# Values and gate with features on the partitions, the step weight inside the exponent, and the last sequence moved ahead in the tail

## What was changed

The projections of z come with features on the partitions, two products of 256 columns for a sequence, and x with tokens on the partitions as before but for both halves of a sequence at once. ScalarE copies x without a factor; the factor gx, which stood on the values, goes as its logarithm into the bias of the exponent (pA), and the ratio on the diagonal becomes a difference. The value product gives y with features on the partitions, so that it feeds the output projection directly: the transposes and the copy yT go. The sum of squares is a product with a column of ones on TensorE; ScalarE adds epsilon, which GpSimd did. The steps end one earlier, and the last step's work is written into the tail: the norms of sequences 6 and 7 go ahead of the scatter of sequence 5 on GpSimd, the weights of the shared expert are split elsewhere, x1Tb gets a second buffer, and TensorE gets groups of products whose results nothing reads (hold_clock).

```diff
...
             def rms_rows(b):
-                pool.wait_ge(s_ssq, 2 * b + 2)
-                if b > 0:
-                    pool.wait_ge(s_x1p, 2 * b)
-                gp.tensor_tensor(rms[:, :], ssq[:, :], epsr[:, :], ALU.add).then_inc(s_rm, 1)
                 pool.wait_ge(s_rm, 2 * b + 1)
...
             steps(step)
+            rms_rows(NSEQ - 2)
+            ln_rows(NSEQ - 2)
             rms_rows(NSEQ - 1)
             ln_rows(NSEQ - 1)
+            route_rows(NSEQ - 3)
             route_rows(NSEQ - 2)
+            route_rows(NSEQ - 1)
+            low_part(NSEQ - 2)
             low_part(NSEQ - 1)
-            route_rows(NSEQ - 1)
...
             ac.activation(dta[:, :, :], dta[:, :, :], ACT.Ln, bias=1.0).then_inc(s_abs, 1)
-            ac.activation(spare[:, :], expA[:, 0:1], ACT.Sin, scale=0.0).then_inc(s_A, 1)
             act.wait_ge(s_rw, 64)
...
                 ac.mul(wout[:, c, :], wout[:, c, :], vecs[:, 8 + c:9 + c]).then_inc(s_wo, 1)
+            act.wait_ge(s_nA, 3)
+            ac.activation(lnG[:, :, :], gx[:, :, :], ACT.Ln).then_inc(s_lnG, 1)
             act.wait_ge(s_cT, 1)
             ac.copy(cumR[:, :], cumT).then_inc(s_cumR, 1)
+            ac.activation(spare[:, :], expA[:, 0:1], ACT.Sin, scale=0.0).then_inc(s_A, 1)
             act.wait_ge(s_Aneg, 2)
...
-            def gate(b, j):
-                act.wait_ge(s_zx, 2 * b + j + 1)
-                if not isinstance(b, int) or b > 0:
-                    act.wait_ge(s_sz, 2 * b + j - 1)
-                ac.activation(th[:, j, :], Zb[:, 0:DI], ACT.Tanh, scale=0.5).then_inc(s_th, 1)
+            def tanh_z(b):
+                act.wait_ge(s_zx, 2 * b + 1)
+                if b > 0:
+                    act.wait_ge(s_sz, b)
+                ac.activation(th[:, :, :].rearrange("p c t -> p (c t)"), Zb, ACT.Tanh, scale=0.5).then_inc(s_th, 1)
+
+            def keep_x(b):
+                act.wait_ge(s_zx, 2 * b + 2)
+                if b > 1:
+                    act.wait_ge(s_pv, b - 1)
+                ring = 2 * (b % 2)
+                ac.copy(xs[:, ring:ring + 2, :].rearrange("p j f -> p (j f)"), Zb).then_inc(s_xs, 1)
             def exponentials(b):
...
                     act.wait_ge(s_P, b)
+                else:
+                    act.wait_ge(s_rat, 2)
                 for h in range(H):
...
+            def add_eps(b):
+                act.wait_ge(s_ssq, b + 1)
+                if b > 0:
+                    act.wait_ge(s_x1p, 2 * b)
+                ac.activation(rms[:, :], ssqP, ACT.Identity, bias=epsr[:, 0:1]).then_inc(s_rm, 1)
+
             def squares(b):
                 act.wait_ge(s_yg, b + 1)
-                if not isinstance(b, int) or b > 0:
-                    act.wait_ge(s_rm, 2 * b)
-                for j in range(2):
-                    ac.activation(sq[:, :], yg[:, j, :], ACT.Square, scale=DI ** -0.5, accum_out=ssq[:, j:j + 1]).then_inc(s_ssq, 1)
-                    act.wait_ge(s_ssq, 2 * b + j + 1)
-
-            def copy_yT(b):
-                act.wait_ge(s_yT, b + 1)
-                ac.copy(yT[:, :, :, :].rearrange("p j c t -> p (j c t)"), Mb).then_inc(s_yTc, 1)
+                if b > 0:
+                    act.wait_ge(s_ssq, b)
+                ac.activation(sq[:, :, :], yg[:, :, :], ACT.Square, scale=DI ** -0.5).then_inc(s_sq, 1)
             def copy_x1T(b):
                 act.wait_ge(s_x1T, b + 1)
-                if not isinstance(b, int) or b > 0:
-                    act.wait_ge(s_x1l, b)
-                ac.copy(x1Tb[:, :], Mb[:, 0:L]).then_inc(s_x1Tb, 1)
+                if b > 1:
+                    act.wait_ge(s_x1l, b - 1)
+                if b > 1:
+                    act.wait_ge(s_lg, b - 1)
+                ac.copy(x1Tb[:, b % 2, :], Mb[:, 0:L]).then_inc(s_x1Tb, 1)
                 act.wait_ge(s_x1Tb, b + 1)
-                ac.copy(x1h[:, bass.ts(b, L)], x1Tb[:, :]).then_inc(s_x1h, 1)
+                ac.copy(x1h[:, bass.ts(b, L)], x1Tb[:, b % 2, :]).then_inc(s_x1h, 1)
             def normal_rows(b):
...
             def step(k):
...
                     squares(k - 1)
-                    copy_yT(k - 1)
                 if live(k, 1):
-                    gate(k + 1, 0)
+                    tanh_z(k + 1)
+                if live(k, -1):
+                    add_eps(k - 1)
+                if live(k, 1):
                     exponentials(k + 1)
+                    keep_x(k + 1)
                 if live(k, -1):
...
                     copy_x1T(k - 1)
-                if live(k, 1):
-                    gate(k + 1, 1)
                 if live(k, -2):
                     lay_rows(k - 2)
-                if live(k, 1) or k == NE - 1:
+                if live(k, 1):
                     split_high(k + 1)
...
             steps(step)
+            squares(NSEQ - 2)
+            add_eps(NSEQ - 2)
+            split_high(NE)
+            lay_rows(NSEQ - 3)
             squares(NSEQ - 1)
-            copy_yT(NSEQ - 1)
+            add_eps(NSEQ - 1)
+            normal_rows(NSEQ - 2)
             lay_rows(NSEQ - 2)
+            copy_x1T(NSEQ - 2)
             normal_rows(NSEQ - 1)
...
             dve.wait_ge(s_nA, 3)
-            v.tensor_scalar(gx[:, :, :], gK[:, :, :], 0.25, None, ALU.mult).then_inc(s_rat, 1)
-            v.reciprocal(nratio[:, :, :], gK[:, :, :]).then_inc(s_rat, 1)
-            dve.wait_ge(s_rat, 2)
-            v.tensor_tensor(nratio[:, :, :], nratio[:, :, :], dtK[:, :, :], ALU.mult).then_inc(s_rat, 1)
-            dve.wait_ge(s_rat, 3)
-            v.tensor_scalar(nratio[:, :, :], nratio[:, :, :], -1.0, None, ALU.add).then_inc(s_rat, 1)
-
-            def bcast(ap, n):
-                return ap.rearrange("p o h -> p h o").broadcast_to([P, H, n])
-
-            def gate(b, j):
-                ring = 2 * (b % 2)
-                dve.wait_ge(s_th, 2 * b + j + 1)
+            v.scalar_tensor_tensor(out=nratio[:, :, :], in0=dtK[:, :, :], scalar=0.25, in1=gx[:, :, :],
+                                   op0=ALU.mult, op1=ALU.subtract).then_inc(s_rat, 1)
+            dve.wait_ge(s_lnG, 1)
+            v.tensor_tensor(pA[:, :, :], pA[:, :, :], lnG[:, :, :], ALU.add).then_inc(s_rat, 1)
+
+            def gate(b):
+                dve.wait_ge(s_th, b + 1)
                 if b > 1:
-                    dve.wait_ge(s_pv, b - 1)
                     dve.wait_ge(s_yg, b - 1)
-                v.tensor_tensor(xs[:, bass.ds(ring + j, 1), :].rearrange("p o (h d) -> p (o h) d", h=H),
-                                Zb[:, DI:2 * DI].rearrange("p (h d) -> p h d", h=H),
-                                bcast(gx[:, bass.ds(2 * b + j, 1), :], HD), ALU.mult).then_inc(s_xs, 1)
-                v.scalar_tensor_tensor(out=szr[:, bass.ds(ring + j, 1), :].rearrange("p o d -> p (o d)"),
-                                       in0=th[:, j, :], scalar=1.0,
-                                       in1=Zb[:, 0:DI], op0=ALU.add, op1=ALU.mult).then_inc(s_sz, 1)
+                v.scalar_tensor_tensor(out=szr[:, b % 2, :, :].rearrange("p c t -> p (c t)"),
+                                       in0=th[:, :, :].rearrange("p c t -> p (c t)"), scalar=1.0,
+                                       in1=Zb, op0=ALU.add, op1=ALU.mult).then_inc(s_sz, 1)
             def turn(b):
...
             def gated(b):
                 dve.wait_ge(s_pv, b + 1)
-                dve.wait_ge(s_sz, 2 * b + 2)
+                dve.wait_ge(s_sz, b + 1)
                 if b > 0:
-                    dve.wait_ge(s_yT, b)
-                    dve.wait_ge(s_ssq, 2 * b)
-                v.tensor_tensor(yg[:, :, :], Yb, szr[:, 2 * (b % 2):2 * (b % 2) + 2, :], ALU.mult).then_inc(s_yg, 1)
+                    dve.wait_ge(s_o, b)
+                    dve.wait_ge(s_sq, b)
+                v.tensor_tensor(yg[:, :, :], Yb, szr[:, b % 2, :, :], ALU.mult).then_inc(s_yg, 1)
             def norm(b):
...
                 if live(k, 1):
-                    gate(k + 1, 0)
+                    gate(k + 1)
                 if live(k, -1):
...
                 if live(k, 1):
-                    gate(k + 1, 1)
-                if live(k, 1):
                     diagonal(k + 1)
-                if live(k, 0) or k == NE:
-                    split_low(k)
+                if k == 0:
+                    split_low(0)
+                if live(k, 0):
+                    split_low(k + 1)
                 if k == 3:
...
             steps(step)
+            weigh(NSEQ - 1)
+            norm(NSEQ - 2)
             split_low(NE)
+            gated(NSEQ - 1)
+            shift_rows(NSEQ - 2)
+            choose(NSEQ - 3)
             norm(NSEQ - 1)
+            positions(NSEQ - 3)
             shift_rows(NSEQ - 1)
...
             choose(NSEQ - 1)
+            positions(NSEQ - 1)
             dve.wait_ge(s_rope, 2 * NSEQ)
             low(0, 0)
-            positions(NSEQ - 1)
...
-            def project_zx(b, j):
-                if b > 0 or j > 0:
-                    pe.wait_ge(s_sz, 2 * b + j)
+            def project_z(b):
+                if b > 0:
```

(129 more changed lines are left out.)

## The computation

```python
proj = hidden @ W_in                       # z, x, B, C, dt
dt = softplus(proj[..., -4:] + dt_bias)
alpha = exp(-dt * exp(A_log)); beta = 0.5 * dt * alpha; gamma = 0.5 * dt
B, C = rope(B, theta), rope(C, theta)      # theta = cumsum(dt) * inv_freq
h = alpha * h + beta * B_prev x_prev^T + gamma * B_t x_t^T   # over the sequence
y = (C_t h) * silu(z)
y = y / sqrt(mean(y * y) + 1e-6) * norm_weight
x = layernorm(x + y @ W_out)
# 8 routed experts, the top 2 of a softmax, and a shared one; 128 -> 512 -> 128
out = layernorm(x + shared(x) + sum(combine[:, e] * expert_e(x)))
```

## Baseline

| what | value |
|---|---|
| time, median of 3 | 333.68 us |
| profiled execution: time, span | 331.49 us, 329.7 us |
| granted TensorE clock, mean | 0.854 |
| busy, share of the span: PE, PEld, DVE, ACT, POOL | 75%, 60%, 69%, 51%, 48% |
| weighing of sequence 0, of sequence 7 starts | 38.08 us, 154.44 us |
| last positions written (posu, L932) | 187.94 us |
| TensorE's wait for the first routed rows | 7.2 us, to 198.78 us |
| 200 to 330 us: PE busy, granted clock | 101.66 us, 0.91 |

### Its profile

How to read it: one execution, slowest core, us unless ns; L and a number is a source line. 1 busy time by engine, 2 the same in 40 slices (tenths; PEclk the granted TensorE clock), 3 DMA queues, 4 the chain that set the end, 5 groups by cost and what they waited for, 6 DMA issues and landing times.

```text
span 329.7 us, 6757 instructions
## 1 busy us (share of the span) xinstructions
PE 246.3 (75%) x2075; PEld 196.4 (60%) x2075; DVE 227.2 (69%) x615; ACT 168.4 (51%) x444; POOL 159.8 (48%) x204
## 2 busy tenths in 40 slices
PE   7995897777957596778472928999999999987500
PEld 4682476556645475657462717887777777776500
DVE  1376777798878888868545894867666666666790
ACT  2557553565544426354422914566555555565453
POOL 8224343744746467457361640055555555544381
PEclk9799997996967869696756587999999999999755
DMA  7746995040403011031110111122222222100713
GB/s 214 328 135 211 402 407 167 7 122 16 146 9 88 0 47 53 16 83 38 58 35 1 34 37 49 43 67 58 57 69 60 60 58 66 49 19 17 240 35 93
DMA packets 22037, 30.45 MB, mean 92 GB/s; under 512 B 2960, under 2 KB 16983, under 8 KB 22004
## 3 DMA queue, kind: packets, MB, share of 16 engines
q1 hardware_dynamic: 18800, 25.04, 23.8%
q0 software_dynamic: 2496, 4.27, 3.9%
q10 hardware_dynamic: 708, 0.72, 0.7%
HBM read 15.88 MB, written 15.04 MB: 94 GB/s over the span
## 4 chain that ended last, share of the span: by engine, by line
PE 28%; DVE 23%; issue 9%; ACT 7%; POOL 7%; another core or an unknown queue 4%; DMA 2%; ACTq 1%; SPq 0%; DVEq 0%; POOLq 0%
PE ps L1364 5%; POOL routed_rows L512 5%; ACT dt L708 4%; PE ps L1363 4%; PE ps L1362 3%; PE ps L1306 2%; DVE U L1001 2%; PE ps L1307 2%; PE ps L1308 2%; DVE q L895 2%; DVE V L1003 2%; PE ps L1250 2%; DVE U L839 1%; PE ps L1218 1%
## 5 line engine op out<-in xcount | busy, mean ns | idle before, releaser
L534 POOL DMA_INDIRECT routed_results<-cum,idall x46 | 48.1, 1045 | 59.5 <-ACT cum L716 50.1
L512 POOL DMA_INDIRECT routed_rows<-rows,posu x32 | 37.3, 1165 | 34.1 <-DVE posu L932 26.2
L1001 DVE CAST U<-dt 128x512 f16<-128x512 f32 x62 | 27.9, 451 | 33.6 <-PE ps L1364 24.6
L1363 PE MATMUL ps<-w2p,U 128*128 (+1 forms) x248 | 50.9, 228 | 0.1
L1362 PE MATMUL ps<-w2p,V 128*128 (+1 forms) x248 | 50.9, 228 | 0.0
L1364 PE MATMUL ps<-w2p,U 128*128 (+1 forms) x248 | 50.2, 225 | 0.3 <-issue 0.3
L1003 DVE TENSOR_TENSOR V<-dt,U 128x512 f16<-128x512 f32 x62 | 43.2, 696 | 2.1
L708 ACT ACTIVATE dt<-ps,bcur 128x256 f32<-128x256 f32 x92 | 36.2, 483 | 0.0
L1306 PE MATMUL ps<-xh,sc 128*128 128x256 f16 x92 | 25.2, 274 | 3.9 <-ACT dt L708 3.7
L1363 PEld LDWEIGHTS ps<-w2p,U 128*128 128x128 f16 x248 | 25.0, 101 | 3.5 <-issue 0.5
L1362 PEld LDWEIGHTS ps<-w2p,V 128*128 128x128 f16 x248 | 25.0, 101 | 2.0 <-issue 0.6
(11 more groups left out here) (222 smaller groups left out, 684.5 us busy)
## 6 DMA issues: line engine op xcount, KB each, us to landing
routed_rows<-filler SPq DMA_DIRECT2D x13, 660.0 KB, 10.3
cum<-routed_rows SPq DMA_DIRECT2D x23, 132.0 KB
w1r<-in_w SPq DMA_DIRECT2D x9, 256.0 KB, 2.9
w2r<-in_w SPq DMA_DIRECT2D x9, 256.0 KB, 3.5
cum<-cum_rows SPq DMA_DIRECT2D x4, 512.0 KB, 5.2
dt<-cum_rows SPq DMA_DIRECT2D x4, 512.0 KB, 5.2
hid<-in_hidden SPq DMA_DIRECT2D x4, 256.0 KB, 5.5
cosT<-routed_results SPq DMA_DIRECT2D x2, 512.0 KB, 4.4
```

What stands on the lines that cost most here:

```text
L512: gp.indirect_dma_start(out=xg, out_offset=bass.IndirectOffsetOnAxis(ap=posu[:, b % 4, 2 * c + j:2 * c + j + 1], axis=0), in_=rows[:, b % ...
L534: gp.indirect_dma_start(out=yk, out_offset=bass.IndirectOffsetOnAxis(ap=idall[:, r, s:s + 1], axis=0), in_=yr[:, r % 4, s, :], in_offset=None,
L1001: v.tensor_copy(gh[:, par, w], g[:, par, w]).then_inc(s_gh, 1)
L1363: te.matmul(to, gh[:, par, c0:c0 + P], w2e[:, f, 1, :], start=False, stop=False)
```

## A guess before measuring

What counts is when the first routed rows arrive, with VectorE fullest mid-stage and GpSimd's scatters binding in places. 333.7 - 5.5 - 0.5 - 6 = 321.7 us, predicted as 322 us, range 314 to 330.

## Timing with the edit

| | before | after |
|---|---|---|
| time, median of 10 | 332.66 us (330.26 to 334.52) | 324.51 us (323.73 to 330.4) |
| profiled execution: time, span | 331.49 us, 329.7 us | 323.89 us, 322.1 us |
| granted TensorE clock, mean | 0.854 | 0.865 |

The account below looks back on a forecast made before the run.

Parts of the forecast that it names:

- the steps: In the eight-sequence stage: less work, mainly on VectorE, saves 0.8 us in each of seven steps, 5.5 us.
- the tail: Before the first routed rows: norm 7 goes ahead of sequence 5's scatter, last scatter issued near 186 us, saving 6 us.
- the preparation: The shorter preparation of the ratios saves 0.5 us.
- The way to the other side: ScalarE's copy of x and TensorE's fillers on path cost 1 us a step, 5 us in tail: 337 us; slower 0.04.

## Looking back

### Why the total was forecast rightly, and the steps wrongly

The forecast was 322 us, from 6 us of the tail, 5.5 us of the steps and 0.5 us of the preparation. Measured were 324.51 us after 332.66 us. The direction and the range held. The gain was 8.2 us instead of 12, and nearly all of it came from one term. That the total is so near is in part luck: the tail gave 2.5 us more than its term, and that made up for almost half of the 5.5 us that the steps did not give.

**The main cause: the order of the tail.** Before, two engines' lists held norm 7 (the normalisation of the last sequence), on which the choices of experts 6 and 7, the last scatter and the first routed rows all hung. VectorE gated sequence 7 at 165.45 us, 6.3 us after its value products had ended, because norm 6 and the choice of experts of sequence 5 stood ahead of the gate. GpSimd had the scatter of sequence 5 ahead of the power that norm 7 needs (the instruction that makes the root mean square), so the norm came 2.92 us behind its output projection. With the gate and the norms put ahead, norm 7 came 12.22 us behind the last weighing instead of 18.60 us, and the stretch from the last weighing (VectorE's product of scores and exponentials) to the first routed rows fell from 44.34 us to 35.85 us, more than the whole of the span's 7.6 us.

That the order of the tail gives this gain is shown. The kernel before with that order alone needed 36.08 us for the stretch and reached 0.9754 of its time (interval 0.9658 to 0.985), the whole change 0.9753; the new layout alone needed 42.72 us and reached 0.9963 (interval 0.9921 to 1.0006). The new order includes products whose results nothing reads, but without them the kernel took 325.16 us, much the same. It also includes a moved split of the shared expert's weights, which was not run by itself. How the gain divides among the engines is shown only in part: with the old layout and the old order, but all scatters of the steps moved behind norm 7, that norm came 14.34 us behind the last weighing (one profiled execution). So GpSimd's scatters held about 4.3 us of the 6.4 us. The rest, by VectorE's and TensorE's order or the missing transposes, was not taken apart.

**The tail, 6 us forecast: right in the main, too small.** It took 8.49 us out. The forecast had norm 7 wait behind the scatter of sequence 5, and, after the change, three scatters set the end, starting near 167 us, with the last issue near 186 us. The scatters do set the end: the chain that ended last runs through them from 169.55 us on, and the last issue was at 184.97 us, since four issues took about 5 us and the groups stood almost end to end. What the forecast left out is VectorE's gate, which now starts 7.71 us behind the last weighing instead of 11.01 us.

**The steps, 0.8 us for each of seven: this step failed.** Weighing 0 to weighing 7 went from 116.36 us to 115.56 us, and in the kernel without the unread products, whose steps are the same, it took 117.38 us: no gain that can be told from the spread. The instructions did get cheaper, as reckoned: 0.69 us where four of 0.42 us stood. What was wrong was to count busy time of the fullest engine as time of its path. Three things show where VectorE's saved time can have gone; how much of it each took is not shown:

- In the first three sequences its diagonal updates now come early and run beside GpSimd's rotation; they were busy for 12.61 us instead of 7.06 us, 2.03 us of it still in the preparation. Every run with the new layout showed 4.59 to 4.60 us for the first of them, against 2.57 us with the old one.
- In three of the later steps its weighing waits 0.4 to 1.0 us (up to 1.9 us with the sum of squares left unread) that no finished product explains. With the scatters moved out of the steps that wait vanished, and four steps took 74.01 us against 75.25 us with the old layout so treated. But all seven took 117.16 us against 116.19 us, so no saving is shown there either.
- GpSimd's power waits for the new way of the sum of squares (TensorE, then ScalarE behind the tanh), 9.9 us in five steps. With the sum left unread in sequences 0 to 5 four steps took 75.91 us, against 74.88 us with it, so that wait by itself does not hold the steps.

What then sets the length of these steps stays open. The chain that ended last does run through scatters of the steps, but with them moved away four steps of the old layout took 75.25 us, before 74.87 us. So they are not the bound alone, as the forecast had it in places; something of about the same length seems to stand beside them. VectorE's list with its waits for TensorE and ScalarE is left, which no run took apart.

**The preparation, 0.5 us: about right at like clock, but hidden in the profiled pair.** There weighing 0 came 0.95 us later. The clock between 15 and 20 us was granted at 1.00 in the profile before and at 0.69 in the one after. Sorted by that clock over all runs, weighing 0 starts with the old layout at 38.08 us (1.00) and at 39.34 and 40.07 us (0.66 and 0.75), with the new one at 37.26 to 37.70 us (0.99 to 1.00) and at 39.01 and 39.03 us (0.70 and 0.69): 0.3 us to 1 us less at like clock.

**The way to the other side** had TensorE's unread products cost 5 us in the tail and ScalarE's copy of x 1 us a step. The products cost about 2.6 us (12.22 us against 9.65 us from the last weighing to norm 7) and gave back about 2.2 us later. Without them the kernel took 325.16 us: no gain and no loss that can be measured. The copy of x does stand on the chain that ended last, at 60.30 us (0.59 us) and at 147.92 us (0.47 us), but the steps did not grow.

### What to carry to other kernels

Look first at what each in-order engine has queued ahead of the small instructions that the last chain needs: here a scatter of 5.7 us stood before a power of 0.72 us, and a norm and a choice of experts before a gate, and a change of order was worth nearly all of the 8 us. Busy time taken from the fullest engine is worth nothing until the trace shows which wait ends last behind it; ask also where the engine will now stand when it comes earlier, since it may meet a neighbour it used to miss. When several parts are changed at once, run each alone before crediting any, and look at how much the same code differs from run to run before crediting a stretch with less than that.

### What the hardware showed that was not expected

VectorE's instructions with two operands in SBUF took longer beside GpSimd's work on SBUF. Eight diagonal updates took 4.60 us instead of 2.57 us: the first four ended 0.14 to 0.15 us behind one of GpSimd's instructions (two of the rotation, two selections) and took 0.99, 1.36, 0.71 and 0.72 us, the last four 0.34 us each. A subtraction of 16 columns took 0.99 us beside the rotation and 0.17 us without it. The Trainium skill, "SBUF — State Buffer", section "SBUF: two separate sides", says that the two engines share a port pair by an exclusive lock, which a VectorE instruction with two SBUF inputs needs against a GpSimd instruction that reads SBUF, and that the later one waits for the whole instruction of the other. This case's trace agrees for those instructions: the subtraction at 110.39 us ended at 111.38 us, the rotation's instruction beside it at 111.34 us. The weighing reads one operand from PSUM, and with the new layout it still waited 0.4 to 1.9 us in some steps with scatters, and in none with them moved out; the mechanism was not found.

Filler products on TensorE did not raise the clock at once: four of them ran from 157.63 us in 1.87 us, and the value products behind them still ran at the lower level (0.52 granted from 155 to 164 us; 0.50 is 1.2 GHz). From 164 us it was 1.00, the level of 2.4 GHz. The engine had been busy without a break before that (9.00 of 9 us), while the kernel without fillers, with an idle of 2.29 us ahead of the last output projection, was granted 0.50 from 162 to 172 us.
